# A four-layer graph network on one core: six row buffers with indices loaded by the sync queue, logits two groups ahead, and a first layer whose quarters are all scanned by ScalarE

## What was changed

- `NBUF` goes from 4 to 6 in layers 1 and 3; layer 2 keeps 4 (`NBUF2`). `kvg` now overlays the place of `ac`.
- Indices for layers 1 and 3 come to the small tile by a DMA of the sync queue instead of a GpSimd copy; in layer 2 VectorE copies them. GpSimd waits for the load of its group and no longer for the landing of an earlier gather.
- In layer 1 the logits are written two groups ahead.
- In layer 0 all four quarters are seen by ScalarE (32 more activations a block), `hbeta` is computed ahead of the scan, and the update of a block's rows moves from the block's end to behind the first list's coding in the next block; the wait for the degree matmul stands only before the write that needs it.
- `x` arrives in two halves, the ring's first two slots are loaded ahead of the constants, and block 0's matmuls wait tile by tile.

```diff
-SEEN = 2 * (NQ - 1)
+SEEN = 2 * NQ
-NBUF = 4
+NBUF = 6
+NBUF2 = 4
...
     # sync queue: load_adj(k)
+                def load_index(g):
+                    sp.dma_start(stage[:, g.b, :], node_flat[:, bass.ds(QC * g.q, QC)]).then_inc(ac_full[k][g.b], 16)
...
                 def step(g):
                     adj_read(sp, k, g.q)
-                    load(g.ahead(NBUF - 1))
+                    if k != 2:
+                        load_index(g.ahead(bufs - 1))
+                    load(g.ahead(bufs - 1))
...
     # GpSimd: gather_nodes(k)
                 def gather(g):
-                    q, b = g.q, g.b
-                    pool.wait_ge(staged[k], q + 1)
+                    b = g.b
+                    if isinstance(g.q, int) and g.q < firsts[k]:
+                        pool.wait_ge(first_staged, sum(firsts[n] for n in range(1, k)) + b + 1)
+                    elif k == 2:
+                        pool.wait_ge(staged2, g.q - firsts[2] + 1)
+                    else:
+                        adj_loaded(pool, k, g, turns)
...
                 def step(g):
-                    nodes_gathered(pool, k, g)
-                    settle(pool)
-                    place_index(g.ahead(NBUF))
                     pool.wait_ge(pv_done[k], g.q + 2)
-                    settle(pool)
-                    gather(g.ahead(NBUF - 1))
+                    gather(g.ahead(bufs - 1))
...
     # ScalarE: see(nb, b), hbeta moved from its end to its start
-                for q in range(NQ - 1):
+                for q in range(NQ):
...
     # VectorE, layer 0: reduce_slot(nb, q)
-                if q == 0:
-                    dve.wait_ge(deg_done, nb + 1)
-                if q == NQ - 1:
-                    nc.vector.tensor_reduce(seen_of(nb)[:, :, q * MQ:(q + 1) * MQ].rearrange("p t m -> p m t"),
-                                        ring[:, q, :, :].rearrange("p m (t n) -> p m t n", t=TB), AX.X, ALU.max,
-                                        apply_absolute_value=True)
...
                 link.end()
+                if q == 0:
+                    dve.wait_ge(deg_done, nb + 1)
                 nc.vector.tensor_tensor(degp[:, q, :], quarter_sum[:, 0, :], quarter_sum[:, 1, :],
                                         ALU.add).then_inc(slot_summed[q], 1)
...
     # VectorE, layer 0: block0(nb, last)
                         code(last, q)
+                        if q == 0:
+                            update(last)
                         if q > 1:
                             lists(last, q - 2)
...
                 mark(nb)
-                update(nb)
                 if last is not None:
                     list_quarters(last, TB - 1)
...
     # VectorE, layer 1
             def step1(g):
-                logits(g.ahead(1))
                 maxima(g.ahead(1))
+                logits(g.ahead(2))
                 add_up(g)
...
     # VectorE, layer 2: step2(g)
+                ahead = g.ahead(NBUF2)
+                nodes_gathered(dve, 2, g)
+                settle(dve)
+                nc.vector.tensor_copy(stage[:, b, :], node_flat[:, bass.ds(QC * (ahead.q + begin2), QC)]).then_inc(staged2, 1)
                 dve.wait_ge(pv_done[2], q + 3)
...
     # TensorE, layer 0: block0(nb, last)
                     for m in range(MQ):
+                        if last is None:
+                            pe.wait_ge(ht_ready[0], q * MQ + m + 1)
```

More of the change, by code:

```diff
@@ L52 @@
 DT = DB * TB
-FIXED = (T - DT) // NBUF - 1
+FIXED = (T - DT) // NBUF2 - 1
 EARLY = 2 * MQ
-EACH = (DB * T - EARLY) // (FIXED * NBUF)
-MOST2 = (T - DT) * NP // NBUF
+EACH = (DB * T - EARLY) // (FIXED * NBUF2)
+MOST2 = (T - DT) * NP // NBUF2
 FT = 8
@@ L125, in build @@
         stage = sb("stage", [P, NBUF, QC], I32)
+        adj_stage = sb("adj_stage", [P, 2, QC], I32)
         node_flat = sb("node_flat", [P, FLAT * QC], I32)
@@ L138, in build @@
         step_at = sb("step_at", [P, STEPS])
+        step_at2 = sb("step_at2", [P, MOST2])
         steps = sb("steps", [P, 2])
@@ L141, in build @@
         sparse = sb("sparse", [P, 1])
-        below = sb("below", [P, STEPS])
+        below = sb("below", [P, MOST2])
         qnum = sb("qnum", [P, 3])
@@ L167, in build @@
         quarters = work[:, 29192:29448].rearrange("p (b s) -> p b s", b=2)
[L169 to L174, removed]
+        ac = work[:, 0:3072].rearrange("p (b c n) -> p b c n", b=NBUF, c=QC)
+        hg1 = work[:, 3072:6168].rearrange("p (b c f) -> p b c f", b=NBUF, c=QC)
+        hg2 = work[:, 2048:4096].rearrange("p (b c f) -> p b c f", b=NBUF2, c=QC)
+        kvg = work[:, 0:6144].rearrange("p (b c f) -> p b c f", b=NBUF, c=QC)
+        neg = work[:, 6168:6680]
+        lgT = work[:, 6680:7704].rearrange("p (b c n) -> p b c n", b=2, c=QC)
         e = work[:, 8704:12800].rearrange("p (b h m) -> p b h m", b=2, h=H)
@@ L181, in build @@
         aggT2 = work[:, 20496:20496 + BW]
-        outT, hmean, sm = (work[:, 15360 + P * n:15360 + P * n + P] for n in range(3))
-        qs = work[:, 16384:16896].rearrange("p (b n) -> p b n", b=NBUF)
-        mk = work[:, 16896:17920].bitcast(BF16).rearrange("p (b n) -> p b n", b=NBUF)
+        outT, hmean = (work[:, 15360 + P * n:15360 + P * n + P] for n in range(2))
+        sm = work[:, 15616:16384]
+        qs = work[:, 16384:17152].rearrange("p (b n) -> p b n", b=NBUF)
+        mk = work[:, 17152:18688].bitcast(BF16).rearrange("p (b n) -> p b n", b=NBUF)
         junks = work[:, 24704:24960].rearrange("p (n f) -> p n f", n=2)
@@ L220, in build @@
         bounds_ready = sem("bounds_ready")
-        staged = {k: sem(f"staged{k}") for k in range(4)}
+        adj_staged = sem("adj_staged")
+        first_staged = sem("first_staged")
+        staged2 = sem("staged2")
         ag_full = [sem(f"ag_full{h}") for h in range(4)]
@@ L228, in build @@
         q_out = sem("q_out")
-        ac_full = {k: [sem(f"ac_full{k}_{b}") for b in range(NBUF)] for k in (1, 2, 3)}
-        hg_full = {k: [sem(f"hg_full{k}_{b}") for b in range(NBUF)] for k in (1, 2, 3)}
+        ac_full, hg_full = ({k: [sem(f"{name}{k}_{b}") for b in range(n)] for k, n in ((1, NBUF), (2, NBUF2))}
+                            for name in ("ac_full", "hg_full"))
+        ac_full[3], hg_full[3] = ac_full[1], hg_full[1]
         link_a = sem("link_a")
@@ L275, in build @@
         post_done = {k: sem(f"post_done{k}") for k in (1, 2, 3)}
-        x_full = sem("x_full")
+        x_full = [sem(f"x_full{i}") for i in range(2)]
         hbeta_ready = sem("hbeta_ready")
@@ L348, in build, with __init__, turns_of, each_quad @@
         class Quad:
-            def __init__(self, turn, b):
-                self.turn, self.b, self.q = turn + b // NBUF, b % NBUF, NBUF * turn + b
+            def __init__(self, turn, b, bufs=NBUF):
+                self.turn, self.b, self.q, self.bufs = turn + b // bufs, b % bufs, bufs * turn + b, bufs
             def ahead(self, n):
[L354 to L359, removed]
+                turn = self.turn + (self.b + n) // self.bufs if (self.b + n) // self.bufs else self.turn
+                return Quad(turn, (self.b + n) % self.bufs, self.bufs)
+        def turns_of(eng):
+            return eng.value_load(stepsi[0:1, 0:1], min_val=1, max_val=STEPS)
+        def each_quad(eng, body, last=None):
+            last = turns_of(eng) if last is None else last
             with eng.Fori(0, last) as i:
@@ L367, in sparse_quads @@
             for turn in range(FIXED):
-                for b in range(NBUF):
-                    body(Quad(turn, b))
+                for b in range(NBUF2):
+                    body(Quad(turn, b, NBUF2))
                     if beside:
-                        beside(turn * NBUF + b)
+                        beside(turn * NBUF2 + b)
             if between:
@@ L375, in sparse_quads @@
             with eng.Fori(FIXED, last) as i:
-                for b in range(NBUF):
-                    body(Quad(i, b))
+                for b in range(NBUF2):
+                    body(Quad(i, b, NBUF2))
             return last
@@ L384, in quad_of_unit, with loads_of_layer_1, adj_loaded, nodes_gathered @@
             return -(-(u + 1 - EARLY) // EACH) - 1
[L386 to L390, removed]
+        BUFS = {1: NBUF, 2: NBUF2, 3: NBUF}
+        def loads_of_layer_1(g, turns):
+            return turns + (1 if g.b < NBUF - 1 else 0)
+        def adj_loaded(eng, k, g, turns=None):
+            parts = {1: 2, 2: 1, 3: 3}[k]
+            copied = 16 if k != 2 and g.b < NBUF - 1 else 0
+            done = 32 * loads_of_layer_1(g, turns) - copied if k == 3 else 0
+            eng.wait_ge(ac_full[k][g.b], 16 * parts * (g.turn + 1) - copied + done)
+        def nodes_gathered(eng, k, g, turns=None):
+            done = 16 * QC * loads_of_layer_1(g, turns) if k == 3 else 0
+            eng.wait_ge(hg_full[k][g.b], 16 * QC * (g.turn + 1) + done)
         def quad_value(eng, table, q, most):
@@ L417, in _ @@
         def _(sp):
```

(82 more changed lines are left out.)

30 lines of the change are left out of this document (15 added, 15 removed).

## The computation

```python
# layer 0: degree-normalised sum
x = x + ((adj @ h + beta[:, None] * h) / (adj.sum(1) + beta)[:, None]) @ K0 + b0
# layer 1: attention whose logits are adj times a score of the column
score  = (h @ Hv)[:, 0]
x = x + softmax(where(adj != 0, adj * score[None, :], -1e30), -1) @ h
# layer 2: sum of neighbours, two projections
x = x + relu(concat([h, adj @ h], -1) @ W.T + b)
# layer 3: four-head attention, masked where adj == 0
q, k, v = (h @ Wq + bq, h @ Wk + bk, h @ Wv + bv)          # 4 heads of 32
out = softmax_masked(q k^T / sqrt(32)) @ v                  # empty rows give 0
x_r = h @ Ws + bs
g   = sigmoid(concat([out, x_r, out - x_r], -1) @ Wb)
x = x + g * x_r + (1 - g) * out
```

## The kernel as it stood

| | |
|---|---|
| median of 3 runs | 1559.46 us (1559.34 to 1568.68) |
| profiled execution, own time | 1561.87 us |
| its span | 1559.8 us |
| TensorE matmul busy | 1026.2 us (66%) |
| VectorE busy | 935.9 us (60%) |
| ScalarE busy | 673.0 us (43%) |
| GpSimd busy | 852.5 us (55%) |
| DMA | 216.41 MB, mean 139 GB/s |
| granted TensorE clock, mean | 0.796 of full speed |

### Its profile

The page is one execution under the profiler, slowest core; times in us unless marked ns, Lnnn a source line. Parts: engine busy times, 40 slices in busy tenths (PEclk is TensorE's granted clock), DMA queues, the critical chain, the costliest instruction groups (busy, mean ns, idle before and its releaser), DMA issues.

```text
span 1559.8 us, 28786 instructions
## 1 busy us (share of the span) xinstructions
PE 1026.2 (66%) x6426; PEld 652.4 (42%) x6426; DVE 935.9 (60%) x2411; ACT 673.0 (43%) x2716; POOL 852.5 (55%) x996
## 2 busy tenths in 40 slices
PE   0977987987984514556565648992747777777770
PEld 0534534534533303445444524441525544454540
DVE  3687797797797323555555571003446776677768
ACT  4994634644500302333333341000636666666662
POOL 3005676676788766666666604665044555555550
PEclk9987897897896555555556569996868999999995
DMA  8644665666512543455444786866233444433361
GB/s 286 242 158 159 213 198 171 209 195 182 216 54 61 152 90 96 105 106 103 106 107 107 88 269 203 301 198 67 78 110 89 102 97 103 92 97 103 101 82 54
DMA packets 97838, 216.41 MB, mean 139 GB/s; under 512 B 23222, under 2 KB 64058, under 8 KB 92154
## 3 DMA queue, kind: packets, MB, share of 16 engines
q0 software_dynamic: 30304, 72.24, 24.2%
q1 hardware_dynamic: 66330, 126.87, 23.4%
q10 hardware_dynamic: 1152, 16.78, 2.7%
HBM read 180.35 MB, written 32.13 MB: 136 GB/s over the span
## 4 chain that ended last, share of the span: by engine, by line
PE 35%; DVE 24%; issue 22%; DVEq 5%; DMA 4%; another core or an unknown queue 3%; ACT 3%; POOL 2%; ACTq 0%; SPq 0%; POOLq 0%
PE ps L1487 10%; PE ps L1585 6%; PE ps L1471 4%; DVE work L1301 3%; DMA work<-kv_table,stage 3%; DVE work L1161 3%; PE ps L1505 2%; ACT unread L748 2%; PE ps L1637 2%; PE ps L1628 2%; POOL work L653 2%; PE ps L1447 2%; DVEq L393 2%; PE ps L1545 1%
## 5 line engine op out<-in xcount | busy, mean ns | idle before, releaser
L653 POOL DMA_INDIRECT work<-h_table,stage x296 | 283.8, 959 | 189.4 <-issue 90.5
L653 POOL DMA_INDIRECT work<-kv_table,stage x204 | 195.0, 956 | 218.4 <-PE ps L1647 118.5
L602 POOL DMA_INDIRECT work<-in_adj_rows,stage x192 | 252.9, 1317 | 73.1 <-issue 52.1
L748 ACT ACTIVATE unread<-work 128x128 bf16<-128x128 f32 x768 | 225.6, 295 | 146.7 <-DMA work<-in_adj_rows 141.4
L1487 PE MATMUL ps<-work,h_wide 128*128 128x512 f32 x512 | 248.8, 643 | 36.8 <-ACT h_wide L702 36.8
L1487 PEld LDWEIGHTS ps<-work,h_wide 128*128 128x128 f32 x512 | 103.5, 208 | 167.4 <-issue 167.4
L1301 DVE CUSTOM_DVE_ANT_0 work<-ps,work 128x512 f32<-128x512 f32 x200 | 140.3, 748 | 52.0 <-remote 31.7
L748 ACT ACTIVATION_READ_ACCUMULATOR unread<-work 128x1 f32 x768 | 143.4, 187 | 0.0
L834 ACT ACTIVATE work<-work 128x512 f32<-128x512 f32 x197 | 139.7, 713 | 4.9 <-DVE work L1310 4.5
L1637 PE MATMUL ps<-ident,work 128*128 128x128 f32 x776 | 116.8, 287 | 35.3 <-DVE work L1317 20.5
L1545 PE MATMUL ps<-ident,work 128*128 128x128 f32 x196 | 51.3, 412 | 112.6 <-DVE work L1161 56.7
(11 more groups left out here) (215 smaller groups left out, 1929.3 us busy)
## 6 DMA issues: line engine op xcount, KB each, us to landing
work<-in_adj_rows SPq DMA_DIRECT2D x36, 2048.0 KB
work<-adj_table SPq DMA_DIRECT2D x74, 256.0 KB
work<-in_adj_rows ACTq DMA_DIRECT2D x8, 2048.0 KB
adj_table<-work POOLq DMA_DIRECT2D x102, 128.0 KB
mask_table<-work SPq DMA_DIRECT2D x51, 128.0 KB, 1.7
work<-mask_table SPq DMA_DIRECT2D x51, 128.0 KB
work<-h_table,stage POOLq DMA_INDIRECT x296
kv_table<-work SPq DMA_DIRECT2D x32, 128.0 KB
```

The source lines that it names most:

```text
L602: nc.gpsimd.indirect_dma_start(out=ag[:, h, c, :], out_offset=None, in_=adj_rows, in_offset=bass.IndirectOffsetOnAxis(ap=stage[:, h // 2, ...
L653: nc.gpsimd.indirect_dma_start(out=rows[:, b, c, :], out_offset=None, in_=table, in_offset=bass.IndirectOffsetOnAxis(ap=stage[:, b, c:c + ...
L748: ins = nc.scalar.activation(unread[:, m % (MQ // 2) * TB + t, :], ring[:, q, m, t * P:(t + 1) * P], ACT.Abs, accum_out=seen[:, b, t, q * ...
```

## Forecast, written ahead of the run

Serial loops in the first, second and fourth layers were taken as bounds, each touched by the change. Savings of 24 + 31 + 15 = 70 us gave 1490 us, 8 times in 10 between 1462 and 1520.

## Timing with the edit

Slower: a run takes 1.6% more time than it did.

| | before | after |
|---|---|---|
| median | 1560.87 us (1553.36 to 1568.68, 10 runs) | 1587.81 us (1573.88 to 1601.44, 10 runs) |
| ratio to before | | 1.0165, 95% interval 1.0127 to 1.0203 |
| span of the profiled execution | 1559.8 us | 1583.9 us |

What follows compares the result with a forecast made beforehand.

Steps and rivals of the forecast that it cites:

- Layer 1, forecast 31 us faster: Second layer, sparse attention over groups of 512 columns: 0.65 us saved on each of 48 groups, 31 us.
- the one that priced the gathers: Second layer: GpSimd's gathers bind next, four at 0.94 us and 0.30 us between, 5.0 us, plus some 0.3 us.
- The 5.96 us from which the gain was counted: Second layer: time of a group before the change, in which VectorE waits 1.28 us for transposes of logits just written.
- The other half of the step: Second layer: with logits two groups ahead, the chain of maxima, exponentials and transposes closes in an estimated 4.9 us.
- Layer 3, forecast 15 us faster: Fourth layer: six buffers remove TensorE's 25.7 us wait for gathers; VectorE's own work then holds the loop, so 15 us.
- The first layer, forecast 24 us faster: VectorE loses the matmul wait and fourth quarter's maximum: about 20 us over seven blocks, plus 4 us from earlier start.
- the earlier start: First layer: a gain of 4 us, counted besides the 2.5 to 3 us a block.
- The rival: Both attention layers: index and row loads share mask stores' queue; gathers 1 us late add 96 us, about 1585 us; slower 0.04.

## Review

### Why the prediction was wrong

**The main cause.** The gain in the group loop of layer 1 did not come, because indirect gathers cost that loop 1.5 to 1.6 us each (9.15 us for six, 6.41 us for four), GpSimd's waits included, and not the 1.25 us at which GpSimd issues them; and gathering five groups ahead instead of three made the starts of layers 1 and 3 longer by 11.5 and 10.8 us.
A group of layer 1 was forecast at 5.3 us and took 6.41 us; before, it took 6.20 us. Left alone, GpSimd issues a group's four gathers in 5.0 us. Between 620 and 860 us it was held for another 52.9 us, 1.4 us a group: 31.1 us by loads, and 21.8 us where it waits for value products, mostly by releases that the trace has no name for ("remote") and that come several us after the recorded end of the product. The number of gathers sets the group. With two in place of four, loads and buffers kept, a group took 4.48 us (the kernel 1476.57 us), and VectorE's waits for such late releases were gone from the loop; with six it took 9.15 us (the kernel 1736.32 us), 1.53 us for each, where issuing alone takes 7.5 us. No kernel with four gathers came below 6.05 us a group. That figure was measured with a pause of GpSimd added, whose own sequence takes 5.8 us there, so that it too is four times 1.5 us is no further evidence. That the logits written two groups ahead gained anything in this loop cannot be seen; it was not run alone.
By stretches, the profiled execution became 24.1 us longer: the two starts by 11.5 and 10.8 us, the groups of layer 1 by 10.0 us in all, and a stretch between the two layers by 4.7 us, against 9.3 us gained in the loop of layer 3 and 3.9 us in the first layer.

**Layer 1, forecast 31 us faster, came out 21.5 us slower.** The step that failed is the one that priced the gathers: "four at 0.94 us and 0.30 us between, 5.0 us, plus some 0.3 us". The 5.0 us are right for issuing; the 0.3 us stood for all that GpSimd would wait for, and 1.4 us were measured. The start, with five groups gathered ahead instead of three, was put at nothing and cost 11.5 us. The 5.96 us from which the gain was counted are the distance of one pair of groups, and the mean over 47 groups was 6.20 us. The other half of the step is supported: with logits two groups ahead, VectorE's waits before the maxima that are put down to TensorE's transposes or to issue fell from 46.3 to 22.7 us between 620 and 860 us, though 33.3 us of late releases took their place; and with two gathers the chain over VectorE, ScalarE and TensorE closed in 4.48 us, where 4.9 us was estimated, at a mean granted TensorE clock of 0.78 instead of 0.61 (620 to 800 us).

The Trainium skill ("Perfetto Trace Analysis", section "DMA Instruction — SWDGE (GPSIMD)") says that the profile's end of such an instruction is the moment at which the last descriptor has been generated, not the one at which the data has moved. This case's trace agrees: the last of the 24 gathers at the start of layer 1 ends in its record at 609.06 us, and 32 packets, 0.07 MB, of GpSimd's DMA queue are moved after that. The same page (section "GPSIMD Engine Instruction") advises timing GpSimd's instructions by the spacing of their starts or over many iterations. Here the two differ, 1.25 us against about 1.5 us, because the second, taken over 47 groups, holds GpSimd's waits as well; the forecast needed the second.

**What the faster issue did.** While many gathers are issued, others are late. In the trace of the changed kernel a value product recorded from 705.79 to 707.70 us is seen by VectorE, ScalarE and GpSimd only at 713.1 to 713.8 us; at the start of layer 1 it is worse (timeline):

```profile
579.22 1.00 POOL L691 DMA_INDIRECT work<-h_table,stage  x1 [1.09 <-issue]
...
593.30 1.81 PE L1600 MATMUL ps<-work 128*128 128x128 f32 x8
...
608.11 0.95 POOL L691 DMA_INDIRECT work<-h_table,stage  x1 [0.30 <-issue]
...
613.38 0.60 ACT L822 ACTIVATE work<-ps 128x512 f32<-128x512 f32 x1 [14.77 <-remote]
613.49 0.35 DVE L1221 SCALAR_TENSOR_TENSOR work<-work,ps 128x128 f32 x1 [10.53 <-remote]
```

24 gathers stand without a break between 579.22 and 609.06 us, for five groups and one more; the product of 593.30 us is taken up at 613.4 us. In the kernel before, with three groups and one more, the same happens on a smaller scale:

```profile
583.07 1.00 POOL L653 DMA_INDIRECT work<-h_table,stage  x1 [0.57 <-issue]
...
597.60 1.92 PE L1560 MATMUL ps<-work 128*128 128x128 f32 x8
...
602.04 0.94 POOL L653 DMA_INDIRECT work<-h_table,stage  x1 [0.30 <-issue]
...
605.92 0.35 DVE L1189 SCALAR_TENSOR_TENSOR work<-work,ps 128x128 f32 x1 [4.27 <-remote]
```

That row stood in the trace of the kernel before, and hinted that a burst of gathers is not free. With two gathers a group, VectorE's waits of this kind are gone from the loop. With four buffers again, both starts were as short as before, 23.2 and 29.5 us; the kernel still took 1582.16 us, 0.81% more than before, because a group of layer 1 then took 6.71 us, which is not explained.

At this start the delay is not a backlog in the gathers' transfers. The DMA view of the changed kernel has all 24 gathers, 32 packets each, on GpSimd's queue (q0) from 579.2 to 610.5 us, and no packet of that queue from 610.5 to 614 us, the second line being all that it lists there (packets, MB, share of 16 engines):

```profile
q0 software_dynamic: 768, 1.59, 25.1%
...
q1 hardware_dynamic: 144, 0.00, 2.2%
```

So the data had moved some 3 us before the product was taken up. Where the delay arises stays open: matmul ends in a profile are modelled, so the product itself or the message of its end may be late.

**Layer 3, forecast 15 us faster, came out 1.5 us slower.** The mechanism was right: TensorE's 25.7 us of waiting for gathers fell to 2.3 us, and the loop became 9.3 us shorter. The step that failed is that the start was put at nothing: five groups are gathered ahead there instead of three, and from the first gather to the first value product it took 40.7 us instead of 29.9 us. All the kernels with six buffers had 40.1 to 40.9 us there, those with four 29.5 to 30.4 us.

**The first layer, forecast 24 us faster, gave 3.9 us.** A block became 2.1 us shorter, against 2.5 to 3 us forecast, and the last list was coded 16.2 us earlier. The step that failed is the silent one, that the end of the lists is the end of the layer. GpSimd's row gathers run on after the last list is coded, for 72.4 us before and 84.7 us after, with GpSimd busy for 51.8 and 59.4 us of that. From its first row gather to its last it took 449.0 us before and 448.9 us after, so the shorter blocks of VectorE gave nothing; what the layer gained is that GpSimd's first row gather was issued 3.8 us earlier, near the 4 us forecast for the earlier start. This is read from the two traces. That GpSimd ends last could have been read in the trace of before, where the layer's last gather is at 574.0 us and the last list at 501.6 us.

**The rival.** The prediction named late gathers by way of the loads as the strongest way to a slower kernel: 1 us a group in both attention layers, with 1585 us, and 1587.81 us was measured. That the totals agree is luck. The mechanism was seen in layer 1 only, where GpSimd waits 31.1 us for loads in those 240 us, 0.8 us a group; in layer 3 it has no such wait, and most of the loss lies in the two starts. Index loads alone, added to the kernel before, cost 0.3%, and with GpSimd copying again and no index loads the kernel still took 1568.73 us, 0.54% more than before. With a pause of GpSimd ahead of each group, and the loads kept, its waits for them disappeared in the same stretch and the kernel took 1571.97 us; so how late the loads are depends on how densely GpSimd issues, by which path is not shown.

**Not settled.** The 4.7 us between layers 1 and 3 are not assigned; over all the kernels run that stretch lies between 234 and 263 us. The first layer's part was not run alone; its 3.9 us are read from the two traces.

### What to carry to other kernels

What an indirect gather costs a loop is read from a long stretch in which gathers are what binds, not from the distance of two records on the engine that issues them, which leaves out what that engine waits for; if no stretch is bound by them, a kernel with half or one and a half times as many gathers shows it. Before a chain is shortened, compare its period with that cost times the number of gathers: here 6.20 us stood against four times 1.53 us, 6.1 us. Before a stage is sped up, ask which engine ends it: here the lists came 16.2 us earlier and the gathers that use them 3.9 us. A deeper lead needs a burst at the start of every loop, and the longer start can cost more than the lead saves: in layer 3, 10.8 us against 9.3 us.

### What the hardware showed that was not expected

- An indirect gather of 128 rows of 516 bytes: 0.94 us in the record, 1.25 us from start to start, about 1.5 us in the period of a loop that such gathers bind (9.15 us for six), the issuing engine's waits included.
- While such gathers stand close together, a semaphore increment of TensorE can be taken up several us after the recorded end of the matmul (5.4 us in the group shown), in a burst of 24 gathers 18 us after; with half the gathers, no such wait of VectorE is left in the loop.
- In that burst the gathers' own packets kept pace with their issue: all had moved by 610.5 us, the last gather's record ending at 609.06 us, and the other engines went on only at 613.4 us.
- In the same burst VectorE is late in another place as well: an addition ahead of which the program has a register load began after 3.76 us that the profile puts down to issue; in the loop of the kernel before this was 0.7 us on average (17.3 us in 25 times).
